# The last local transformer in 21 steps, with each feed-forward kept within one step

## What was changed

A plan now lists which tile of which layer each step takes, and for each step whether its keys, its rows (attention) and its feed-forward are made. Counted back from the 256 rows that a core puts out, 21 of the 24 tiles have keys, 20 have rows and 19 have a feed-forward. Tile 0 of the third layer has keys alone, and the last three layers have tiles 1 to 3 only. Cores whose own rows begin a sequence now read their rows in the third and fourth tile, with the tables and the mask moved there at the start of the phase. For 16 heads the feed-forward of tile n-1 now lies wholly within step n, so that all of it sits between its output projection (g = 0, 1) and the projections at the end; the Newton chain of q and k takes the variance of the feed-forward's norm as one more column. The last phase handles two tiles in place of four. The second sublayer keeps its schedule and all its tiles.

```diff
+            dve.tensor_copy(core[:], core_id[:])
+            dve.drain()
+            for b in range(BATCH):
+                dve.tensor_scalar(first_of_batch[:, b:b + 1], core[:], float(b * SHARE), None, ALU.is_equal)
+            dve.drain()
+            dve.tensor_tensor(S.at_start[:], first_of_batch[:, 0:1], first_of_batch[:, 1:2], ALU.add)
+            dve.drain()
+            dve.tensor_scalar(S.inside[:], S.at_start[:], -1.0, 1.0, ALU.mult, ALU.add)
...
+    close = G == 8
     behind = {"q": -2, "k": -2, "v": -1, "qT": -1, "kT": -1, "oT": 1, "wo": 1, "rows": 1, "norm": 2, "gate": 2, "value": 2, "down": 2}
     q_turns, k_turns, values = ([(what, c) for c in range(NC)] for what in ("qT", "kT", "v"))
-    if G == 8:
-        ffn_at = {"norm": 1, "gate": 3, "value": 4, "rows": 5, "down": 6}
-        aux[G - 1], aux[G] = q_turns, projected[:2] + k_turns + values + projected[2:]
+    if close:
+        behind |= {what: 1 for what in ("norm", "gate", "value", "down")}
+        ffn_at = {"rows": 2, "norm": 6}
+        aux = [[] for _ in range(G + 1)]
+        aux[0], aux[1] = [("oT", c) for c in range(NC)], [("wo", 0)]
+        aux[G - 1], aux[G] = q_turns + [("gate", 0), ("value", 0)], values + [("down", 0)] + k_turns + projected
...
+    part_of = {what: "keys" for what in ("q", "k", "v", "qT", "kT")}
+    part_of |= {what: "rows" for what in ("oT", "wo")}
+    part_of |= {what: "ffn" for what in ("rows", "norm", "gate", "value", "down")}
+    keys_before, rows_before, ffn_before = ([sum(needed[part][:n]) for n in range(N + 1)] for part in ("keys", "rows", "ffn"))
...
-        return 0 <= n - behind[what] < N
+        return 0 <= n - behind[what] < N and needed[part_of[what]][n - behind[what]]
 
     def parts(n):
 
-        return 0 <= n < N, present(n, "v"), present(n, "wo")
+        return 0 <= n < N and needed["rows"][n], present(n, "v"), present(n, "wo")
...
+                if needed["keys"][n + 1]:
+                    if first(n + 1, "keys"):
...
+            def shifted(to, x, t):
+                x0 = t * P
+                act.activation(to[0:64, :], x[0:64, x0 + 1:x0 + 1 + P], ACT.Copy)
+                if t == EDGE:
+                    act.activation(to[64:P, 0:1], x[64:P, x0:x0 + 1], ACT.Copy, scale=S.inside[64:P, 0:1])
+                    return act.activation(to[64:P, 1:P], x[64:P, x0 + 1:x0 + P], ACT.Copy)
+                return act.activation(to[64:P, :], x[64:P, x0:x0 + P], ACT.Copy)
...
-                    if present(n, "q") and g == G - 1:
+                    if present(n, "q") and g == G - 1 and not close:
                         shift_tokens(n + 2)
-                    if out and g == ffn_at["rows"]:
+                    if present(n, "rows") and g == ffn_at["rows"]:
...
+                    if it == projected[0] and close:
+                        shift_tokens(n + 2)
                     copy_out(n, it)
...
+            if EDGE is not None:
+                dve.wait_ge(consts, 32)
+                moves = ((rope_sb[:, :, EDGE:nt], rope_sb[:, :, 0:nt - EDGE]), (band_sb[:, EDGE], band_sb[:, 0]))
+                for there, at_start in moves:
+                    dve.tensor_scalar(there, there, S.inside[:, 0:1], None, ALU.mult)
+                dve.drain()
+                for there, at_start in moves:
+                    dve.scalar_tensor_tensor(out=there, in0=at_start, scalar=S.at_start[:, 0:1], in1=there, op0=ALU.mult, op1=ALU.add).then_inc(placed, 1)
...
+                ffn = present(n, "rows")
+                both = [x[:, 0 if prep else 2 * heads:2 * heads + ffn] for x in (ss, rn, rt)]
+
+                def roots_start():
+                    if ffn:
+                        dve.wait_ge(*is_copied(n, ("rows", 0)))
+                        dve.bn_stats(stats[:], hr[:])
+                        dve.drain()
+                        dve.bn_aggr(mv[:], stats[:])
+                    dve.drain()
+                    if prep:
+
+                        dve.wait_ge(k_rotated, done(keys_before, n + 1))
+                        dve.tensor_scalar(ss[:, 0:2 * heads], ss[:, 0:2 * heads], 1e-24, None, ALU.max)
+                    if ffn:
+                        dve.tensor_scalar(ss[:, 2 * heads:], mv[:, 1:2], EPS, None, ALU.add)
+                    dve.drain()
+                    dve.tensor_scalar(both[1].bitcast(I32), both[0].bitcast(I32), -0.5, NEWTON_START, ALU.mult, ALU.add)
+                    dve.drain()
+                    newton(dve, *both)
+
+                def roots_end():
+                    newton(dve, *both)
+                    newton(dve, *both)
+                    if ffn:
+                        dve.tensor_scalar(hn[:], hr[:], mv[:, 0:1], rn[:, 2 * heads:], ALU.subtract, ALU.mult).then_inc(hn_ready, 1)
+                    if prep:
+                        dve.drain().then_inc(norm_ready, 1)
...
-                steps = {0: [lambda: squares(0)], 1: [lambda: squares(1)], 2: [norms_start], 3: [norms], 5: [turn_q]} if G == 8 else \
+                steps = {0: [lambda: squares(0)], 1: [lambda: squares(1)], 5: [turn_q]} if close else \
                     {0: [lambda: squares(0), lambda: squares(1)], 1: [norms_start], 2: [norms], 3: [turn_q]}
-                ffn_steps = {1: [("norm", affine)], 4: [("value", gated)], 6: [("down", add_down)], G: [("rows", normalise)]} if G == 8 else \
+                ffn_steps = {G - 1: [("value", gated)], G: [("down", add_down)]} if close else \
                     {1: [("norm", affine)], 3: [("value", gated)], G: [("down", add_down), ("rows", normalise)]}
...
+                    if close and g == ffn_at["norm"] and ffn:
+                        affine()
+                    if pairs:
                         if g % 2 == 0:
                             dve.tensor_copy(*transposed(dve, n, g)).then_inc(pT_ready[0], 1)
-                    if out and g == NC + 1:
+                    if out and g == (1 if close else NC + 1):
                         add_result()
+                    if close and (prep or ffn) and g in (3, 4):
+                        (roots_start, roots_end)[g - 3]()
...
+def rows_needed(nt, depth, window):
+
+    plan, keys, rows, ffn = [], [], [], []
+    least = nt * P - OWN
+    for l in reversed(range(depth)):
+        of_keys, of_rows, of_ffn = ([t for t in range(nt) if (t + 1) * P > least - back] for back in (window + 1, 1, 0))
+        plan = [(l, t) for t in of_keys] + plan
+        keys, rows, ffn = [True for t in of_keys] + keys, [t in of_rows for t in of_keys] + rows, [t in of_ffn for t in of_keys] + ffn
+        least -= window + 2
+    return plan, {"keys": keys, "rows": rows, "ffn": ffn}
...
+    if out is None:
+        plan = [(l, t) for l in range(depth) for t in range(nt)]
+        needed = {part: [True] * len(plan) for part in ("keys", "rows", "ffn")}
+    else:
+        plan, needed = rows_needed(nt, depth, window)
...
-    finish_phase(nc, S, f"{name}_end", None, 0, None, None, out, nt, turn=out is None, out_stored=S.out_stored)
+                            wo, w1, w2, a[prefix + "vecs"], a[f"rope{window}"], a[f"band{window}"], plan, needed)
+    if out is None:
+        finish_phase(nc, S, f"{name}_end", None, 0, None, None, None, nt)
+    else:
+        output_phase(nc, S, f"{name}_end", out, nt)
...
+    n, first = OWN // P, nt - OWN // P
...
+            for place in range(nt // n):
+                sp.dma_start(out[place * OWN:(place + 1) * OWN, :].rearrange("(t p) d -> p t d", p=P), y[:]).then_inc(S.out_stored, 16)
...
+            dve.tensor_tensor(r[:], ps[:, 2, 0:n * P].rearrange("p (t d) -> p t d", t=n), S.x_tok[:, first:nt, :], ALU.add)
```

More of the change, by code:

```diff
@@ L12 @@
 I32 = mybir.dt.int32
+U32 = mybir.dt.uint32
 AX = mybir.AxisListType.X
@@ L887, in local_transformer_phase @@
     TILES = nt
-    N = depth * TILES
+    N = len(plan)
+    step_of = {x: n for n, x in enumerate(plan)}
     S_BUFS = 4
@@ L1026, in _ @@
             for l in range(depth):
-                b, last = l % 2, (l - 1) * TILES - 1
+                b, last = l % 2, step_of.get((l - 2, TILES - 1))
                 sp.wait_ge(tables, l)
@@ L1082, in _ @@
[L1082 to L1093, removed]
@@ new lines, in _ @@
+                if needed["keys"][n + 1]:
+                    if first(n + 1, "keys"):
+                        pool.wait_ge(tables, l + 1)
+                    for i, c in ((i, c) for i in range(2) for c in range(NC)):
+                        pool.wait_ge(*is_copied(n - 1, ("qk"[i], c)))
+                        if n >= 0 and needed["keys"][n]:
+                            pool.wait_ge(*is_filled(n - 1, (("qT", "kT")[i], c)))
+                        last = rotate(pool, i, n + 1, c)
+                        if c == NC - 1:
+                            last.then_inc((q_started, k_started)[i], 1)
+                    pool.drain()
+                    pool.wait_ge(norm_ready, done(keys_before, n + 2))
+                    turned_by_position(pool, 1, n)
@@ L1111, in fill @@
                     m = n - behind[what]
```

(58 more changed lines are left out.)

149 lines of the change are left out of this document (81 added, 68 removed).

## What the kernel has to compute

```python
# x: (2, 1024, 128); DEPTH 6, HEADS 16, DIM_HEAD 64, WINDOW 32, DIM_INNER 341
def shift_tokens(t):
    a, s = jnp.split(t, 2, -1)
    s = jnp.pad(s, ((0, 0), (1, 0), (0, 0)))[:, :-1]
    return jnp.concatenate([a, s], -1)
...
def attn_layer(x, Wqkv, qs, ksc, Wo):
    q, k, v = split_heads(x @ Wqkv)
    q, k = l2norm(q) * qs, l2norm(k) * ksc
    q, k = rotary_xpos(q, k)
    # position i attends to the keys j with i - 32 <= j <= i, all in its window of 32 or the one before
    return local_attention(q, k, v) @ Wo
def ffn_layer(x, g, bln, W1, b1, W2, b2):
    xn = (x - mean) / jnp.sqrt(var + 1e-05) * g + bln
    a, gate = jnp.split(xn @ W1 + b1, 2, -1)
    return a * jax.nn.gelu(gate, approximate=False) @ W2 + b2
for i in range(DEPTH):
    x = attn_layer(shift_tokens(x), Wqkv[i], q_scale[i], k_scale[i], Wo[i]) + x
    x = ffn_layer(shift_tokens(x), ln_g[i], ln_b[i], W1[i], b1[i], W2[i], b2[i]) + x
return x
```

## Where the time went without the edit

| | us |
|---|---|
| median of three runs | 3082.67 |
| the profiled execution | 3087.92 |
| its span, core 2 (the cores: 3067.9 to 3086.2) | 3086.2 |
| TensorE busy in four steps, 2456 to 2583 us | 114.33 of 127 |
| ScalarE, VectorE, GpSimd busy in the same four steps | 93.42, 78.90, 67.67 |
| TensorE idle in 2456 to 2963 us (16 steps) before L1190, for ScalarE's copy of pT (L1303) | 23.3 |
| ScalarE idle in 2456 to 2963 us before L1272 (shift of tokens), for VectorE's xT (L1405) | 23.2 |

### One profiled run, no edit

The page is one execution under the profiler, slowest core; times in us unless marked ns, Lnnn a source line. Parts: engine busy times, 40 slices in busy tenths (PEclk is TensorE's granted clock), DMA queues, the critical chain, the costliest instruction groups (busy, mean ns, idle before and its releaser), DMA issues. The chain is left out here.

```text
span 3086.2 us, 44205 instructions; the slowest of 8 cores (3067.9 to 3086.2 us)
## 1 busy us (share of the span) xinstructions
PE 2452.6 (79%) x13522; PEld 1612.8 (52%) x13522; DVE 1886.4 (61%) x5129; ACT 1678.2 (54%) x4006; POOL 892.7 (29%) x882
## 2 busy tenths in 40 slices
PE   4898587873884256799999999885748989899896
PEld 1222466661223145455556566554537777777775
DVE  3884477754542999357777777512445666666664
ACT  1687376751551122257777777522236777777773
POOL 4110444421010388300000000001055545455450
PEclk6899699985665577669999999987669999999997
DMA  5110200002000012301111111010020000000000
GB/s 100 20 8 1 67 1 1 1 1 85 1 1 18 26 41 82 80 13 26 26 26 26 26 26 20 1 56 16 1 81 21 10 29 16 28 29 8 8 1 4
DMA packets 69650, 80.19 MB, mean 26 GB/s; under 512 B 8781, under 2 KB 55546, under 8 KB 68218
## 3 DMA queue, kind: packets, MB, share of 16 engines
q1 hardware_dynamic: 66570, 72.13, 9.2%
q10 hardware_dynamic: 2592, 4.72, 0.4%
q0 software_dynamic: 256, 0.52, 0.1%
HBM read 54.49 MB, written 22.74 MB: 25 GB/s over the span
## 5 line engine op out<-in xcount | busy, mean ns | idle before, releaser
L611 PE MATMUL l2a_att_ps<-l2a_att_kT,l2a_att_qT 68*128 68x512 f32 (+3 forms) x1280 | 530.7, 558 | 18.0 <-DMA l2a_att_kT<-l2a_k_node 18.0
L611 PEld LDWEIGHTS l2a_att_ps<-l2a_att_kT,l2a_att_qT 68*128 68x128 f32 x1280 | 237.6, 201 | 229.0 <-issue 204.6
L685 ACT ACTIVATE l2a_att_other<-l2a_att_ps 128x512 f32<-128x512 f32 (+1 forms) x320 | 164.0, 523 | 239.0 <-PE l2a_att_ps L611 239.0
L754 DVE TENSOR_TENSOR l2a_att_s<-l2a_att_ps,l2a_att_other 128x512 f32<-128x512 f32 (+1 forms) x320 | 186.2, 597 | 168.6 <-ACT l2a_att_other L685 168.6
L1327 DVE CUSTOM_DVE_ANT_0 l3f_layers_s<-l3f_layers_ps,l3f_layers_mask 128x160 f32<-128x160 f32 x384 | 108.9, 321 | 146.5 <-PE l3f_layers_ps L1169 139.5
L581 POOL COPY l2a_att_weight<-l2a_weight 128x12 f32<-128x12 f32 x16 | 8.5, 530 | 636.7 <-PE l2a_att_ps L642 636.5
L759 DVE CUSTOM_DVE_ANT_0 l2a_att_s<-l2a_att_s,mask 128x384 f32<-128x384 f32 (+2 forms) x192 | 171.3, 892 | 25.7 <-issue 0.5
L1289 ACT ACTIVATE l3f_layers_s<-l3f_layers_s,l3f_layers_low 128x160 f32<-128x160 f32 x384 | 161.0, 421 | 17.8 <-DVE l3f_layers_low L1327 15.9
L1845 DVE CUSTOM_DVE_ANT_0 l0a_att_dump<-l0a_att_ps,l0a_att_bias 128x1024 f32<-128x1024 f32 x128 | 153.3, 1219 | 25.7 <-PE l0a_att_ps L1693 21.5
L674 ACT ACTIVATE l2a_att_s<-l2a_att_s,l2a_att_least 128x384 f32<-128x384 f32 (+2 forms) x192 | 168.2, 876 | 0.0
L1190 PE MATMUL l3f_layers_ps<-l3f_layers_v,l3f_layers_pT 128*128 128x64 f32 x768 | 142.5, 268 | 31.5 <-ACT l3f_layers_pT L1303 30.2
(11 more groups left out here) (585 smaller groups left out, 6286.6 us busy)
## 6 DMA issues: line engine op xcount, KB each, us to landing
l3f_layers_wqkv<-in_L_ffn_Wqkv SPq DMA_DIRECT2D x6, 1536.0 KB
l2a_k<-l2a_route_k_stage SPq DMA_DIRECT2D x8, 1024.0 KB, 6.3
l2a_att_kT<-l2a_k SPq DMA_DIRECT2D x16, 512.0 KB
l2a_q<-l2a_route_q_stage SPq DMA_DIRECT2D x6, 1024.0 KB
l2a_att_qT<-l2a_q SPq DMA_DIRECT2D x16, 384.0 KB
l2f_w<-in_L_ffn_W SPq DMA_DIRECT2D x2, 2048.0 KB
l3f_layers_wo<-in_L_ffn_Wo SPq DMA_DIRECT2D x6, 512.0 KB
l0a_att_bias<-l0a_vec SPq DMA_DIRECT2D x16, 128.5 KB
```

Source lines behind the costliest of these rows:

```text
L611: mm = pe.matmul(banks[:, c, 0:w], qT[b][0:K, at:at + P], kT[b][0:K, c * L + k0:c * L + k0 + w], start=True, stop=True)
L685: act.activation(other[:, use % 2, 0:w], unit_banks(use)[:, 1, 0:w], ACT.Copy).then_inc(other_ready, 1)
L754: dve.tensor_tensor(x[:, k0:k0 + w], banks[:, 0, 0:w], other[:, use % 2, 0:w], ALU.min).then_inc(unit_read, 1)
```

## Expected

TensorE was taken to bound the steps of the last phase. The terms -95 - 8 - 3 - 7 - 1 + 3 + 16 = -95 us gave 2988 us, with a range of 2958 to 3012.

## Measured

Change in run time: +1.4%.

The changed kernel took 3129.98 us, the median of four runs (3126.64 to 3133.71), against 3082.99 us for the kernel before: a ratio of 1.0141, with a 95% interval of 1.0111 to 1.0171. It is 47 us slower, though it makes 20 attentions and 19 feed-forwards where the kernel before made 24 of each.

What follows compares the result with a forecast made beforehand.

Steps and rivals of the forecast that it cites:

- Tiles left out: Last phase: three whole steps leave the chain of output projections, 95 us, plus 8 and 3 us for smaller savings.
- three whole steps: Chain of output projections in the last phase: three steps of 31.7 us each go, 95 us saved.
- step with keys alone: Last phase: this step keeps k's rotation and scaling and a feed-forward, estimated at 24 us, a saving of 8.
- one more feed-forward: In a full step of the last phase: one further feed-forward is left out, worth 2 to 3 us.
- The end: After the last attention output: one tile's feed-forward left saves 7 us, half the tiles in the last phase 1 us.
- The start: Moved tables, the core's number and the longer start cost about 3 us.
- The new order: Order of work within a step: costs and savings net to +0.8 us a step, 16 us over 20 steps.
- VectorE's Newton chain of the feed-forward: Within a step: VectorE loses one Newton chain, for which nothing much waits; no size of its own given.
- GELU with its table load: ScalarE: GELU, 3 x 0.36 us, a 1.28 us table load and the load back for exp move to step end.
- a wait that falls away: Within a step: the wait for xT goes, 23.2 / 16 = 1.45 us per step saved.
- The other side: Serial step end, GELU to projections, costs 6 us in 20 steps: 120 against 111 saved, 3092 us; slower: 0.02.

## Looking back

### Why the prediction was wrong

The changed kernel took 3130 us where I had forecast 2988 us; the kernel before took 3083. The main cause is the new order of work within a step, a step being the attention of one tile over its eight pairs of heads (pair 0 to pair 7) with all that is done around it. The order makes a step with attention 41.1 us long where it was 31.8, and these 9.3 us in most of 20 steps eat more than the left-out tiles save. Over the six layers TensorE's idle time ahead of the transposes of q alone grew from 20.8 to 114.2 us. That the order is the cause, and not the removal, is shown from both sides. With the tiles left out and the old order kept, which needs four steps in every layer, the kernel took 3058.7 us. With all of the change kept, but k turned only after q and the feed-forward's gate and value placed ahead of the transposes of q, the last local transformer (from the clearing of xm, its buffer of activations, to the final norm's Newton chain, the small dependent operations of VectorE that make a reciprocal square root) fell from 883.7 to 808.6 us, where it was 831.5 before the change, and the kernel took 3053.6 and 3064.7 us in two executions. And in the changed kernel's own trace the steps of the first layers, in which nothing is left out, are already 41 to 42 us long.

The sum term by term. From VectorE's first minimum over the scores, which opens the first step, to its last reciprocal, which closes the last, the attention steps took 757.0 us before and 818.6 us after, 61.6 us more.

- **Tiles left out: right in kind, one step mis-sized.** I took three whole steps at 31.7 us, 95 us, and 8 and 3 us for the step with keys alone and one more feed-forward, 106 in all. The step with keys alone adds 33.5 us, not 24: the gap from one step's start to the next is 74.8 us there, with 41.3 for the step itself. At the old length of a step the removal is worth 4 x 31.8 - 33.5 = 94 us. With the old order kept that step added 27.4 us (59.2 less 31.8), so 6 of the 9.5 us missed here belong to the order too.
- **The end: right in kind, too small.** I said 8 us less; from the last reciprocal to the final norm's Newton chain it is 12.1 us less (33.5 before, 21.4 after).
- **The start: right.** I said 3 us more; from the clearing of xm to the first minimum it is 2.7 us more (41.0 to 43.7).
- **The new order: the step that failed.** I put it at +0.8 us a step, 16 us in all. It is 61.6 + 94 = 155 us, 7.8 us a step over 20 steps, and 9.3 us in an ordinary one. The sum 2.7 - 12.1 - 94 + 155 is the 52 us that the phase grew by.

What I had said of the order, and what the runs showed:

- I weighed ScalarE's load at the end of the step and missed VectorE against GpSimd, which turn q and k, that is, apply the last step of the rotation and the norm to them. By joining the norm of q and k to that of the feed-forward, at pairs 3 and 4 in place of 2 and 3, the change releases the turn of k on GpSimd and that of q on VectorE within a microsecond of each other. VectorE's two operations take 2.75 and 2.77 us in place of 1.58 and 1.23. With k held back until q was done they took 1.22 and 1.23, the stretch from pair 7 to the first half of the result fell from 7.02 to 3.95 us, and the six layers took 45.5 us less. This is the largest part that an edit of its own has priced.
- I said that nothing much waits for VectorE's Newton chain of the feed-forward, which was true where it stood, at the end of the step, with 3.4 us of idle time of VectorE behind it. From this I should have read that its old place was free and its new one is not. With a chain of its own for this norm at pair 4, pairs 4 to 7 took 11.93 us in place of 8.57 and the six layers 890.1 us; 1.6 us of a step's 3.4 are GpSimd's turn of k, which then held up this chain in place of q.
- I named GELU with its table load, and took it for about the size of a wait that falls away. That wait did fall away: ScalarE idled 28.7 us for xT in the attention steps before, and 0.0 after. The loss was less ScalarE's time than the order of TensorE's queue: q's transposes stand ahead of gate and value, so a late q holds up the feed-forward as well. With gate and value ahead of q, and nothing else changed, the six layers took 41.9 us less.
- The clock took its share. With the same 202 matmul records in a step TensorE was idle for 6.2 us more and busy for 3.1 us more, at a granted clock of 0.92 in place of 1.00. The prediction had no term for it.
- The two moves together, k after q and gate and value ahead, gave back 75 us, about half of the 155. What stays is 37.6 - 31.8 = 5.8 us a step. The traces place 2.8 us of it in pairs 0 to 4, where the output projection now stands and the table for exp is loaded first, 2.0 us between the second half of the result and the next pair 0, where the projections wait for down and the shift, and 1.4 us near pair 7. That these moves cause it is argued from their place and not shown; which of them would bring it back wasn't tried.

The other side that I wrote down, for 3092 us, was the serial end of the step, from GELU over down, xT and the shift to the projections, at 6 us in each of 20 steps. From pair 7 to the next pair 0 a step did grow by 6.8 us. But 3.1 us of that lie ahead of the first half of the result and are q against k, which it did not name, and 2.8 us more lie in pairs 0 to 4. I gave slower than before only 0.02, with no row in hand that bounded the price of a reordered step; TensorE's idle time in the four steps that I had read, 12.7 us, did not bound it, as idle time can grow when the order changes.

### What to carry to other kernels

When work leaves a pipeline, price what its new order makes wait before counting steps: 4 steps in 24 left out were worth 94 us here, and 7.8 us on average on each of the other 20 cost 155. Move work out of an engine's free slot only if the place it goes to is free too; idle time on the bottleneck engine is often what small work on other engines was hidden in. Where one event sets two engines going on large operations on the same memory, look at the length of each operation with and without the other before calling either of them cheap, and let the one that is awaited first go first. And when an edit is meant to take such a meeting away, look at what the other engine meets now: with the norms in two chains it met the second chain.

### What the runs showed of the hardware

An operation of VectorE with two operands in SBUF (128 x 1024, f32) takes 1.22 us alone and 2.51 to 3.41 us, 2.75 in the median, beside one of GpSimd. In the timeline GpSimd's operations end at 2738.73 and 2741.57 us and VectorE's at 2739.82 and 2742.66, 1.1 us behind each. VectorE's end lies 1.08 us behind GpSimd's in all 21 steps. That reads as if VectorE did next to nothing until GpSimd's operation was over and then ran at full speed; GpSimd's second operation, which began while VectorE's first ran, took 2.70 us where it takes 1.90 alone. A small operation of VectorE waits as well: when the feed-forward's norm had a Newton chain of its own, one over 128 x 1 took 1.8 us in place of 0.16 in 16 steps, and ended within 0.02 us of GpSimd's. The Trainium skill, page "SBUF — State Buffer", section "Who interferes with whom", says that a two-input instruction of VectorE contends with a GpSimd instruction that reads SBUF, and calls the port pair that the two share an exclusive lock. The trace agrees, with 1.22 us against 2.75.

TensorE's clock made the waits dearer and one gain smaller. The windows of the changed kernel's wait for q and of the work behind it (busy us and count of TensorE, its weight loads, VectorE, ScalarE and GpSimd, then the granted clock):

```profile
2738.00:2742.80 4.80, 0.00 (x0) 0.03 (x1) 4.72 (x3) 0.00 (x0) 4.66 (x3) 0.62 0.00 0
2742.80:2749.00 6.20, 5.77 (x26) 5.37 (x27) 1.80 (x6) 4.54 (x9) 0.03 (x1) 0.50 0.00 0
```

The clock falls to half while TensorE is idle and stays there for the work that follows. After the 4.8 us of waiting for q, the transposes of q ran at 0.24 us apiece (8 in 1.94 us, the level of 1.2 GHz), and they ran at that pace in all 21 steps of the changed kernel; 8 took 1.07 us in the median with k held back. With the feed-forward's norm in a chain of its own TensorE waited 4.3 us or more for that norm in 18 of 19 steps and mostly 0.02 us for q, and 8 took 1.94 us in the median there too. And with k held back nine steps kept the lower level for 10.2 us in place of 3.4, through the last products of the attention, and lost 3 us again.

A table load took 1283 ns, and in the changed kernel it lies bare between the last square and the first exp of a step:

```profile
2761.04 0.59 ACT L1274 ACTIVATE l3f_layers_sq<-l3f_layers_ps 128x512 f32<-128x512 f32 x1
2761.65 1.28 ACT L1336 ACT_TABLE_LOAD   x1
2762.95 0.43 ACT L1336 ACTIVATE l3f_layers_s<-l3f_layers_s,l3f_layers_low 128x160 f32<-128x160 f32 x1
```

The Trainium skill, page "ScalarE: Activation LUTs", section "What ACT_TABLE_LOAD costs", gives about 1283 ns for the load and about 1380 ns more for a drain. The load agrees to the nanosecond. No drain of that length shows here: there are 0.02 us on either side of the load, so that it costs 1.3 us in this kernel.
